# One tile less of lead for the row gathers of a routed feed-forward stage

**Trace summary.** How to read it: one execution, slowest core, us unless ns; L and a number is a source line. 1 busy time by engine, 2 the same in 40 slices (tenths; PEclk the granted TensorE clock), 3 DMA queues, 4 the chain that set the end, 5 groups by cost and what they waited for, 6 DMA issues and landing times.

```text
span 104.0 us, 2202 instructions
## 1 busy us (share of the span) xinstructions
PE 80.0 (77%) x601; PEld 68.2 (66%) x601; DVE 63.4 (61%) x256; ACT 59.2 (57%) x184; POOL 64.0 (62%) x109
## 2 busy tenths in 40 slices
PE   5987999999999699471959699999899999610000
PEld 3765769998978597240739599789798989400000
DVE  4599995756659877993002254333588886888500
ACT  0407598667379899990045366555557796813300
POOL 6749789850004287915777777730187898777770
PEclk9999999999999999995579999999999999996555
DMA  1937999700000000550888778870000101011110
GB/s 35 341 140 222 366 327 291 214 6 3 0 0 9 0 0 0 203 203 16 229 257 250 206 232 247 247 209 6 0 0 25 57 28 50 25 50 54 50 50 25
DMA packets 9674, 12.16 MB, mean 117 GB/s; under 512 B 1426, under 2 KB 7230, under 8 KB 9662
## 3 DMA queue, kind: packets, MB, share of 16 engines
q1 hardware_dynamic: 8276, 9.69, 28.4%
q0 software_dynamic: 1024, 2.11, 8.3%
q10 hardware_dynamic: 362, 0.23, 0.9%
HBM read 6.07 MB, written 2.11 MB: 79 GB/s over the span
## 4 chain that ended last, share of the span: by engine, by line
PE 41%; POOL 16%; DVE 13%; ACT 10%; issue 8%; DMA 8%; POOLq 1%; DVEq 0%
POOL out L538 11%; PE ps_o L1040 11%; PE ps_q L1040 7%; PE ps_k L1040 7%; PE ps_a L1040 6%; POOL rstd L392 4%; DMA x_sb<-L_attn_x 4%; PE ps_r L1040 4%; DMA acc<-x_rows,source 4%; ACT rows L634 3%; ACT hid L713 2%; PE ps_t L1050 2%; DVE stats L798 2%; DVE acc L990 1%; POOLq L78 1%
## 5 line engine op out<-in xcount | busy, mean ns | idle before, releaser
L519 POOL DMA_INDIRECT acc<-x_rows,source x16 | 16.2, 1013 | 7.9 <-issue 4.0
L990 DVE SCALAR_TENSOR_TENSOR acc<-ps_o,share,acc 128x128 f32 x29 | 10.2, 351 | 17.4 <-PE ps_o L1040 15.5
L1040 PE MATMUL ps_o<-w_sb,hid 128*128 x116 | 18.9, 287 | 0.9 <-ACT hid L713 0.8
L538 POOL DMA_INDIRECT out<-k_parts,source x16 | 15.9, 996 | 4.3 <-issue 3.7
L392 POOL TENSOR_TENSOR rstd<-ve,exponent 128x4 f32<-128x4 f32 (+3 forms) x14 | 12.6, 897 | 9.6 <-DVE ve L1028 6.9
L1040 PEld LDWEIGHTS ps_o<-w_sb,hid 128*128 128x128 f32 x116 | 15.2, 191 | 2.1 <-issue 1.5
L713 ACT ACTIVATE hid<-ps_q,shared 128x128 f32<-128x128 f32 x30 | 9.3, 361 | 6.2 <-PE ps_q L1040 5.2
L713 ACT ACTIVATE hid<-ps_k,shared 128x128 f32<-128x128 f32 x28 | 8.7, 362 | 5.2 <-PE ps_k L1040 4.8
L718 ACT ACTIVATE k_parts<-acc,shift,rstd 128x128 f32<-128x128 f32 x15 | 7.0, 488 | 7.9 <-DVE shift L1012 7.9
L1040 PE MATMUL ps_q<-xs_t,shared 128*128 (+1 forms) x60 | 10.5, 299 | 0.4 <-ACT xs_t L708 0.4
L1040 PE MATMUL ps_k<-xs_t,shared 128*128 x56 | 9.7, 295 | 1.3 <-ACT xs_t L708 1.3
(11 more groups left out here) (207 smaller groups left out, 193.8 us busy)
## 6 DMA issues: line engine op xcount, KB each, us to landing
shared<-w_sb SPq DMA_DIRECT2D x29, 129.0 KB, 2.9
w_sb<-L_ffn_w SPq DMA_DIRECT2D x1, 1792.0 KB, 7.5
x_rows<-rows SPq DMA_DIRECT2D x4, 258.0 KB, 2.1
x_sb<-L_attn_x SPq DMA_DIRECT2D x4, 256.0 KB, 4.4
acc<-x_rows,source POOLq DMA_INDIRECT x16, 3.2
out<-k_parts,source POOLq DMA_INDIRECT x16
wqkv_sb<-L_attn_Wqkv ACTq DMA_DIRECT2D x1, 192.0 KB, 4.2
wo_sb<-L_attn_Wout SPq DMA_DIRECT2D x1, 64.0 KB, 4.9
```

What stands on the lines that cost most here:

```text
L519: pool.indirect_dma_start(acc[:, t, :], None, x1_rows, bass.IndirectOffsetOnAxis(ap=source[:, t:t + 1], axis=0), bounds_check=last_token, ...
L538: pool.indirect_dma_start(out_rows, bass.IndirectOffsetOnAxis(ap=source[:, t:t + 1], axis=0), res[:, t, :], None, bounds_check=last_token, ...
L990: dve.scalar_tensor_tensor(out=tile, in0=ps_y[j % 2], scalar=share[:].rearrange("p t e -> p (t e)")[:, bass.ds(t_of[j] * ROW + j, 1)], in1 ...
L1040: return pe.matmul(o, l, r, start=start, stop=stop)
```

**Timings so far.**

| what | value |
|---|---|
| median of three runs | 106.77 us |
| the profiled execution's own time, and its span | 105.73 us, 104.0 us |
| busy share of the span | TensorE 77%, its weight loads 66%, GpSimd 62%, VectorE 61%, ScalarE 57% |
| 16 gathers (L519) | 16.2 us busy, 1013 ns mean, median 3.2 us to landing |
| 16 output scatters (L538) | 15.9 us busy, 996 ns mean |
| 16 copies into `xs_t` (L708) | 265 ns median |
| chain of waits, from 78.95 us on | mostly GpSimd: L538 and L392 |
| granted clock and TensorE's busy time, 50.00 to 53.00 us | 0.50, 2.65 us |
| the same, 53.00 to 55.00 us | 0.96, 1.19 us |
| the same, 55.00 to 58.50 us | 1.00, 2.60 us |
| the same, 58.50 to 63.30 us | 1.00, 4.75 us |

**Computes.**

```python
def reference(...):
    x = _layernorm(x + _L0_attn_ref(x, ...))            # 2 x 1024 x 128
    x = _layernorm(x + _L0_ffn_ref(x, ...))
    return x

def _L0_ffn_ref(h, router_w, w1, b1, w2, b2):           # 14 experts, hidden size 256
    x = h.reshape(-1, 128)
    logits = x @ router_w
    assignments = jnp.argmax(logits, axis=-1)
    weights = softmax(logits)[assignments]
    hid = gelu(x @ w1[assignments] + b1[assignments])
    return (hid @ w2[assignments] + b2[assignments]) * weights
```

**Change tried.** Gather t waits, from t = 3 on, until tile t - 3 has been copied. The destinations, the order of the gathers and all else stay.

```diff
             pool.wait_ge(source_ok, 1)
             for t in range(NT):
-                if t >= 4:
-                    pool.wait_ge(px_ok, t - 3)
+                if t >= 3:
+                    pool.wait_ge(px_ok, t - 2)
                 pool.indirect_dma_start(acc[:, t, :], None, x1_rows,
```

**Estimate beforehand.** The prediction took TensorE's waits for gathered rows, paced by a loop of three tiles, as the bound; 1.3 us of pace and about 0.9 us of late start, near 2.1 and taken as 2.0, gave 108.8 us, range 107.3 to 111.0.

**Outcome.** Slower: a run takes 1.9% more time than it did.

| | kernel before | kernel after |
|---|---|---|
| median, lowest and highest of 10 runs | 106.93 us (105.55 to 108.56) | 108.73 us (107.59 to 111.05) |
| time over time before | 1 | 1.0191, 95% interval 1.0125 to 1.0258 |
| profiled execution: time, span | 105.73 us, 104.0 us | 108.84 us, 107.1 us |

The kernel is 1.9% slower. Ratios are taken over undisturbed executions alone and medians over all of them, so the two need not agree exactly. The two profiled executions lie 3.11 us apart and the medians 1.80 us: the profiled execution of before is near the quick end of its runs, and what follows from the traces explains 3.1 us.

A forecast was written before the change was run, and what follows sets the result against it.

The forecast's parts named there:

- What bounds the stretch: Between 52 and 73 us TensorE feeds steps and transposes that wait for gathered rows; the added wait brings later gathers closer.
- transposes 3 and 4 would wait a microsecond or two more for rows: In TensorE's queue, ahead of second layers: gathers 3 and 4 start near 52.9 and 54.7 us, delaying these transposes 1-2 us.
- The sum: 1.3 us lost over nine tiles plus about 0.9 us from late gathers: near 2.1 us, taken as 2.0 us.
- the late start: Gathers 3 to 5 start late, and about 0.9 us of that isn't made up.
- The loop's total: Transpose to end of copy 0.64 us, release 0.26, landing 3.5: 4.4 us for three tiles, 1.47 each against 1.32 before.
- Nearly all of it reaches the end: Step 13 starts the final norms, and GpSimd's roots and scatters hang from it; nearly all loss reaches the end, 2.0 us.
- The clock: More idling of TensorE between 53 and 59 us may lower its granted clock; unsized, it widens the range upward.
- The rival that landings get shorter: Landings fall to 2.8 us, the loop takes 1.23 per tile, under GpSimd's 1.30; time stays 106.9 us; no separate chance given.

**Why the prediction was right in its total, and where its terms were off.**

The forecast was 108.8 us, within 107.3 to 111.0, and the kernel took 108.73 us in the median.

**What bounds the stretch.** It was said that TensorE waits there for gathered rows, because transposes stand in its queue ahead of second layers. That holds in the main. After the change GpSimd waited ten times for ScalarE's copy, 6.9 us in sum, against twice and 0.8 us before, and two gather landings of 4.26 and 3.83 us lie on the chain of waits, where before there was one of 3.83 us. It was also said that transposes 3 and 4 would wait a microsecond or two more for rows, and this failed: transpose 3 came 0.38 us later, and transpose 4, which came 1.29 us later, waited for no rows; the granted clock of 0.50 had made the work ahead of it slower.

**The main cause.** The measured loss comes from a loop: a tile is transposed, copied, its copy releases the gather three tiles on, the rows take 2.5 to 4.3 us to land, and only then can that tile be transposed. With three tiles in it one tile took 1.49 us on average, where the kernel before ran one in 1.31 us. Transpose 5 was 1.41 us late, and this pace cost 1.70 us more by transpose 14. Three runs bear it out, the second of them most plainly. With gathers waiting two tiles back the pace fell to one tile in 1.86 us and the time rose to 114.36 us. With the same three tiles but the release moved from the copy to the transpose ahead of it, which shortens the loop and changes neither the count nor the first late gathers, the kernel took 1.0066 (1.001 to 1.0121) times the time before, against 1.0191 (1.0125 to 1.0258) for the change. With the new wait kept at gathers 3 to 6 alone, transpose 14 came at 71.68 us in place of 73.41 us, at a pace of 1.29 us; its time, 1.0178 (1.0065 to 1.0291) times that before, is too uncertain to show what this won.

**The sum.** It was put together from 4.4 us for three tiles (0.64 to the end of the copy, 0.26 for the release, 3.5 for the landing), a pace of 1.47 against 1.32 us, 1.3 us lost to the pace over nine tiles and 0.9 us to the late start; that is 2.2 us, put at 2.1 and taken as 2.0. The loop's total was sized well: from transpose 5 to transpose 14 its seven turns took 3.9 to 4.8 us, 4.4 in the mean, and the pace was 1.49 against 1.31 us, which lost 1.70 us over nine tiles. Two of its parts were off and made up for each other: the copy ended 0.64 to 0.99 us after the transpose's start, 0.82 in the mean, since it often has to wait for two gelus in ScalarE's queue, and from issue to transpose a gather took 3.3 us in the mean. The late start was sized too small, 1.41 us against 0.9: gather 5 was issued 0.97 us later, as taken, but its rows took 4.26 us to land in place of 3.83. In the two traces the whole is 3.1 us. That the median moved by 1.80 us, close to the 2.0 of the forecast, is in part luck: the profiled execution of before, 105.73 us, was quick beside its median of 106.93 us, and how large the two terms are in a typical execution isn't shown.

**Nearly all of it reaches the end.** This holds: transpose 14, the first root on GpSimd and the end of the span were each 3.1 us later, and in all eight kernels the span ended 33.4 to 33.7 us after transpose 14 started.

**The clock.** It was named as a risk and not part of the sum. The granted clock did fall, to 0.50 from 56 to 59 us, where before it was 1.00, after TensorE had been busy for 0.45 us of the microsecond before. It isn't the main cause: with filler matmuls the clock stood at 1.00 from 55 to 75 us and the kernel took 109.46 us, 1.0286 (1.0158 to 1.0414) times the time before. Nor could the fall move transpose 5, whose gather had been issued at 55.65 us, ahead of the fall, and whose rows landed just as it started. But TensorE was ready for that transpose only 0.26 us sooner, so the slower clock had used up nearly all the time that quicker rows could have won there. What the fall adds by itself wasn't separated, and why it fell is open: with the fillers TensorE was idle for all of 58 to 59 us, and the clock stayed at 1.00.

**The rival that landings get shorter.** With fewer gathers ahead they did, from a median of 3.2 to 2.9 us, and to 2.8 us with two tiles of lead. The rival was that the loop would then be as quick as GpSimd's pitch. It needed 2.8 us in each turn, and the two landings on the chain took 4.26 and 3.83 us: the long landings, not the median, hold up a queue that runs in order. The Trainium skill, on its page "DMA: Bandwidth & Descriptors", section "Latency and other measured facts", says that a lighter load on device memory makes a transfer's fixed cost smaller; the shorter medians agree in direction, while no run here changed that load alone.

**What the prediction took for granted.** It took the kernel before as it stood, at 1.32 us per tile beside GpSimd's pitch of 1.30 us, and put nothing down for the wait four tiles back; the trace showed only two short waits for copies. With no wait at all the kernel took 0.9854 (0.9799 to 0.9909) times the time before. So the wait four tiles back was a cost already, which one trace of before hardly showed; by which path it costs isn't shown.

**What to carry to other kernels.**

When a producer waits for a consumer some tiles back, add up the loop (consume, release, issue, landing) and divide by the tiles in it. If that is near the pace of the stage, each tile of lead counts; take the long landings for it, not the median, since a queue in order waits for the late one, and a stage that runs at the loop's pace has nothing left to win the time back with. If lead can't be had, release from the earliest event that is safe; in this kernel that meant the transpose in place of the copy behind two gelus, and it took the loss from 1.9% to 0.7%. A wait that protects no buffer is worth trying without: here each gather writes its own part of `acc`, and the kernel without the wait was the fastest.

**What was not expected.**

In seven of the eight kernels a gather issued between 54 and 56 us took long to land, where those issued since 49 us had taken 2.8 to 3.1 us, as far as the traces show their landing. It took 3.83 us in the kernel before, 4.26 us after the change, 4.32 us with the new wait kept at the start alone, 3.8 us with it kept late alone, 4.34 us with fillers, 4.59 us with the release moved to the transpose, and 4.37 us with no wait. With two tiles of lead, the gather issued at 58.52 us took 3.64 us, where the median was 2.8 us. It isn't the only long one: after the change the gather behind it took 4.2 us and gather 14 3.83 us, and before, the last one took 4.3 us. What delays them was not tried; 29 loads of expert weights are issued from 48 to 68 us in the kernel before.

The lead's cost is not even: from no wait to four back 1.5%, from four back to three 1.9%, and from three to two another 5% (114.36 over 108.73 us, the former a single run).
